# Six input loads with rows of up to 4 KB in place of twelve, in a two-stage feed-forward kernel on eight cores

## The chip, the cores and the metric

One Trainium2 chip, eight cores, each with its own share of the batch and its own copy of the weights; the cores exchange nothing. The metric is the device time of the slowest core, in microseconds (us). Before the change three runs gave 59.29 us in the median (58.99 to 59.61).

## The reference, cut to what matters

```python
def cond(E, y, weight):                   # E: x (16, 256, 256), y: cond_1024 (16, 256), weight (256, 256)
    ys = y / sqrt(256)
    d = rsqrt(einsum('bi,io->bo', ys * ys, weight * weight) + 1e-8)
    return einsum('bsi,io->bso', E * ys[:, None, :], weight) * d[:, None, :]

def ffn(x, k0, k1, k2, s0, s1, s2):       # k0 (512, 1024), k1 (1024, 1024), k2 (1024, 256), all boolean
    dense = lambda k, x: x @ where(k, 1.0, -1.0)
    h = s0 * dense(k0, concatenate([x, -x], axis=-1))
    h = s1 * dense(k1, relu(h) * 2)
    return s2 * dense(k2, relu(h) * 2)

out = x + ffn(cond(x, cond_1024, weight), k0, k1, k2, s0, s1, s2)
```

The first layer sees x and -x, so its two halves of k0 fold into one matrix: k0[top] - k0[bottom], with entries -1, 0 and 1, up to a factor that the scales take.

## The kernel before, in words

Each core has two batches of 256 rows, so 512 columns of activations with the features on the 128 partitions. A feature axis of 256 is KD = 2 tiles of 128, one of 1024 is KH = 8. Activations are kept as a high part (ACT rounds it to fp32r) and a low part (DVE takes the difference), so every layer of the feed-forward part runs each weight tile over both parts.

The order on each engine is written out by hand; engines meet through semaphores, and a DMA raises its semaphore to 16 when all of it has landed. The stages are:

- **Loads**, all issued by SP on one queue in this order: `w0` (L139: the first 128 rows of the weight, the modulation vectors and the scales), `x00` (L140), `w1` (L141), `x01` (L142), `x1` (L143), k0 in two halves (L146), k1 in four quarters (L149), k2 (L150). That is twelve loads. A row of one load on one partition has 1024 bytes (`w0` 1052), from `x1` on 2048.
- **Warm-up** of TensorE: 22 dummy matmuls (L297), a wait for `w0`, 4 more (L300).
- **Modulation and variance**: ACT squares the two halves of the weight (L193), each when it has landed. DVE makes `ys2` and four modulated weight tiles (L223). TensorE sums the variance (L312, four matmuls into two banks), ACT takes the root bank by bank (L199), and DVE makes the factor `demod` from it (L237 to L248) in small operations; POOL has made some scalars for it.
- **Projection** (L304): x times the modulated weight, four fp32 matmuls for each of the two batches. In the trace an fp32 matmul stands as two records, so there are 16. Variance of the first half, projection of batch 0 with the first half of the features, variance of the second half, and then the other projections is TensorE's order.
- **Split** of the projection: ACT writes the high part with the factor (L206), DVE the low part (L260).
- **Layer 0**: DVE folds k0 (L254, one instruction for each of 8 output tiles, 256 columns). It waits for the first half of k0, folds tiles 0 and 1, splits both batches, and then folds tiles 2 to 7. TensorE takes output tiles 0 and 1 batch by batch (L344, 16 matmuls of 256 columns), then tiles 2 to 7 over both batches (L356).
- **Layers 1 and 2** (also L356): POOL turns the bits of k1 and k2 into signed weights (L179, L183). ACT (L212, L215) and DVE (L275, L279) split the sums as they come. L356 has 200 matmuls in all: 24 of layer 0, 128 of layer 1, 48 of layer 2.
- **Output**: DVE adds x (L291), and SP stores three pieces.

Where DVE stands in line matters here, since its instructions run strictly in the order written:

```python
            fold(0)                 # waits for the first half of k0
            fold(1)
            dve.wait_ge(demod_made, 1)
            split_proj(0)
            split_proj(1)
            for m in range(SPLIT_M, KH):
                fold(m)             # fold(4) waits for the second half
```

Of the kernel before, what the change touches and what calls it, by code (L numbers as in the profile page):

```python
# [16 lines left out]
P = 128  # L17
BATCH, SEQ, D = 16, 256, 256
HID = 1024
EPS = 1e-8  # L20
# [4 lines left out]
BANKS = 8  # L25
WAKE = 22, 4
WIDE = P
SPLIT_M = 2
K0_LOADS, K1_LOADS = 2, 4

COND, SCALES = D, D + KD * B
FIRST = SCALES + 3
SMALL = FIRST + (KD - 1) * D

# [4 lines left out]

def build(nc, w0, w1, x00, x01, x1, k0, k1, k2, out):  # L40
    fp32, fp32r, u8, bf16 = mybir.dt.float32, mybir.dt.float32r, mybir.dt.uint8, mybir.dt.bfloat16
# [4 lines left out]
    with ctx:  # L46
# [14 lines left out]
        def w(kt):  # L61
            a = FIRST + (kt - 1) * D if kt else 0
            return small_sb[:, a:a + D]

# [37 lines left out]
        def var_bank(m):  # L102

            return bank[KD * m][:, 0:WIDE]

        def of_tile(t, m):
            return t[:, m * B:(m + 1) * B]

# [5 lines left out]

        w_in, k2_in = [sem(f"w_in{kt}") for kt in range(KD)], sem("k2_in")
        x0_in, x1_in = [sem(f"x0_in{kt}") for kt in range(KD)], sem("x1_in")
        k0_in = [sem(f"k0_in{i}") for i in range(K0_LOADS)]
        k1_in = [sem(f"k1_in{i}") for i in range(K1_LOADS)]
# [17 lines left out]
        @block.sync  # L136
        def _(sp):

            sp.dma_start(small_sb[:, 0:FIRST], w0).then_inc(w_in[0], 16)  # L139
            sp.dma_start(x_sb[:, 0, 0], x00).then_inc(x0_in[0], 16)  # L140
            sp.dma_start(small_sb[:, FIRST:SMALL], w1).then_inc(w_in[1], 16)  # L141
            sp.dma_start(x_sb[:, 0, 1], x01).then_inc(x0_in[1], 16)  # L142
            sp.dma_start(x_sb[:, 1], x1).then_inc(x1_in, 16)  # L143
            n = KH // K0_LOADS
            for i in range(K0_LOADS):
                sp.dma_start(k0_sb[:, i * n:(i + 1) * n], k0[i]).then_inc(k0_in[i], 16)  # L146
            n = KH // K1_LOADS
# [12 lines left out]
        @block.gpsimd  # L160
        def _(pool):
            pool.memset(eps[:], EPS).then_inc(eps_made, 1)
            pool.wait_ge(w_in[0], 16)

# [20 lines left out]
        @block.scalar  # L185
        def _(act):

            act.activation(root[:, 0:1], idle[:, 0:1], ACT.Sqrt).then_inc(root_table, 1)


            for kt in range(KD):
                act.wait_ge(w_in[kt], 16)
                act.activation(w2[:, kt], w(kt), ACT.Square).then_inc(w2_made, 1)  # L193

            act.wait_ge(eps_made, 1)
            act.wait_ge(root_table, 1)
            for m in range(KD):
                act.wait_ge(var_summed, m + 1)
                act.activation(of_tile(root, m), var_bank(m)[:, 0:B], ACT.Sqrt, bias=eps[:]).then_inc(root_made, 1)  # L199


            act.wait_ge(demod_made, 1)
            for b in range(B):
                for m in range(KD):
                    act.wait_ge(proj_done, KD * b + m + 1)
                    act.activation(h0[0][:, m, cols(b)], proj_bank(b, m), ACT.Copy,  # L206
                                   scale=demod[:, m * B + b:m * B + b + 1]).then_inc(h0_high, 1)


            for m in range(KH):  # L210
                act.wait_ge(h1_summed, m + 1)
                act.activation(h1[0][:, m], bank[m][:], ACT.Relu).then_inc(h1_high, 1)  # L212
            for m in range(KH):
                act.wait_ge(h2_summed, m + 1)
                act.activation(h2[0][:, m], bank[m][:], ACT.Relu).then_inc(h2_high, 1)  # L215

        @block.vector
        def _(dve):

            dve.wait_ge(w_in[0], 16)  # L220

            def modulate(b, kt):
# [4 lines left out]
                                     ALU.mult, ALU.mult).then_inc(ys2_made, 1)  # L227
            modulate(0, 0)
            modulate(1, 0)
            dve.wait_ge(w_in[1], 16)  # L230
            modulate(0, 1)
            modulate(1, 1)

            dve.wait_ge(root_made, KD)
            dve.reciprocal(rough[:], root[:]).then_inc(demod_steps, 1)  # L237
            for m in range(KD):
                dve.tensor_scalar(of_tile(var, m), var_bank(m)[:, 0:B], EPS, None, ALU.add).then_inc(var_made, 1)
            dve.wait_ge(demod_steps, 1)  # L240
            dve.wait_ge(var_made, KD)
            dve.wait_ge(gain_steps, 4)
# [7 lines left out]
            def fold(m):  # L250

                if m % (KH // K0_LOADS) == 0:
                    dve.wait_ge(k0_in[m // (KH // K0_LOADS)], 16)
                dve.tensor_tensor(wt0[:, m], k0_sb[:, m, 0], k0_sb[:, m, 1], ALU.subtract).then_inc(wt0_made, 1)  # L254

            def split_proj(b):

                for m in range(KD):
# [3 lines left out]
                                             ALU.mult, ALU.subtract).then_inc(h0_split, 1)  # L262

            fold(0)
            fold(1)
            dve.wait_ge(demod_made, 1)
            split_proj(0)
            split_proj(1)
            for m in range(SPLIT_M, KH):
                fold(m)  # L270
# [23 lines left out]
        def _(pe):  # L294

            for i in range(WAKE[0]):
                pe.matmul(bank[1][:, 0:P], idle, idle, start=True, stop=True)  # L297
            pe.wait_ge(w_in[0], 16)
            for i in range(WAKE[1]):
# [7 lines left out]
            def variance(kt):  # L307
# [3 lines left out]
                for m in range(KD):  # L311
                    mm = pe.matmul(var_bank(m), w2[:, kt, m * P:(m + 1) * P], ys2_wide,  # L312
                                   start=(kt == 0), stop=(kt == KD - 1))
                    if kt == KD - 1:
                        mm.then_inc(var_summed, 1)

            pe.wait_ge(ys2_made, 1)
            variance(0)
            for kt in range(KD):
                pe.wait_ge(x0_in[kt], 16)  # L320
                pe.wait_ge(w_mod_made[0], kt + 1)
                for m in range(KD):
                    mm = project(0, m, kt)
                    if kt == KD - 1:
# [88 lines left out]
```

## Time and profile before

| what | value |
|---|---|
| median of three runs | 59.29 us (58.99 to 59.61) |
| the profiled execution's own time | 59.15 us |
| its span, slowest core (core 4) | 57.4 us, 674 instructions |
| spans of the eight cores | 56.3 to 57.4 us |
| PE busy | 52.7 us (92%) |
| DVE, ACT, POOL busy | 20.0, 14.0, 14.3 us |
| HBM read | 2.63 MB |
| first instruction of the 200 matmuls of L356, core 4 | 12.46 us after the span's start |

The span runs from a core's first to its last instruction; the execution's time has 1.8 us more around it. PE is TensorE's matmuls, PEld its weight loads, SPq the queue of SyncE that issues the DMAs. A duration of a matmul record contains its way through the array, so the distance between two starts, and not the duration, tells how fast they follow each other.

### The profile page before, as it was taken

How to read it: one execution, taken by the hardware profiler on the slowest of the kernel's cores; microseconds unless marked ns; L12 is line 12 of the kernel's file. 1: busy time of each engine (PE TensorE's matmuls, PEld its weight loads, DVE VectorE, ACT ScalarE, POOL GpSimd, SP SyncE). 2: the span in 40 equal slices, each digit the busy share in tenths (PEclk: the TensorE clock that was granted, in tenths of full speed). 3: DMA queues.
4: the chain of work that ended last, by engine and by line, in shares of the span. 5: the costliest groups of instructions: out<-in, count | busy, mean ns of one | idle time of the engine just before them, and what ended most of it. 6: DMA issues, size and time to landing. Idle time of an engine off the chain costs nothing.

```text
span 57.4 us, 674 instructions; the slowest of 8 cores (56.3 to 57.4 us)
## 1 busy us (share of the span) xinstructions
PE 52.7 (92%) x266; PEld 44.2 (77%) x266; DVE 20.0 (35%) x43; ACT 14.0 (24%) x26; POOL 14.3 (25%) x20
## 2 busy tenths in 40 slices
PE   4995799989999999999999999999999999999910
PEld 4992586968888888888888888888888888899900
DVE  0042346999999703104022040120401304051130
ACT  4522346156567104021040120401304003000000
POOL 1071000399999999400000000000000000000000
PEclk9999999999999999999999999999999999999999
DMA  0755999970000000000000000000000000003402
GB/s 0 181 99 100 330 186 273 373 276 14 0 11 0 0 0 0 0 0 0 0 0 0 0 0 0 0 0 0 0 0 11 0 0 0 0 0 112 149 14 91
DMA packets 2290, 3.18 MB, mean 55 GB/s; under 512 B 240, under 2 KB 1264, under 8 KB 2288
## 3 DMA queue, kind: packets, MB, share of 16 engines
q1 hardware_dynamic: 2288, 3.15, 19.5%
q8 instruction: 2, 0.03, 0.2%
HBM read 2.63 MB, written 0.52 MB: 55 GB/s over the span
## 4 chain that ended last, share of the span: by engine, by line
PE 74%; DMA 11%; DVE 6%; SPq 4%; issue 1%
PE bank L356 74%; DMA k_sb<-in_k_dram 11%; DVE h_lo L260 3%; DVE wt L254 2%; DVE y_sb L291 1%; SPq L143 1%; SPq L142 1%; SPq L141 1%; SPq L140 1%; SPq L139 1%
## 5 line engine op out<-in xcount | busy, mean ns | idle before, releaser
L356 PE MATMUL bank<-h_hi,wt 128*128 128x512 f32 (+1 forms) x100 | 23.8, 373 | 0.3 <-DVE wt L254 0.3
L356 PE MATMUL bank<-h_lo,wt 128*128 128x512 f32 (+1 forms) x100 | 23.7, 372 | 0.0
L356 PEld LDWEIGHTS bank<-h_hi,wt 128*128 128x128 f32 x100 | 17.8, 188 | 3.7 <-DVE wt L254 0.5
L356 PEld LDWEIGHTS bank<-h_lo,wt 128*128 128x128 f32 x100 | 17.8, 188 | 3.3
L279 DVE SCALAR_TENSOR_TENSOR h_lo<-bank,h_hi 128x512 fp32r<-128x512 f32 x8 | 5.5, 692 | 23.3 <-ACT h_hi L215 23.3
L179 POOL TENSOR_SCALAR wt<-k_sb,twice_sign,minus_sign 128x1024 fp32r<-128x1024 uint8 x8 | 10.8, 1366 | 6.4 <-DMA k_sb<-in_k_dram 6.4
L215 ACT ACTIVATE h_hi<-bank 128x512 fp32r<-128x512 f32 x8 | 4.8, 598 | 24.2 <-PE bank L356 24.2
L212 ACT ACTIVATE h_hi<-bank 128x512 fp32r<-128x512 f32 x8 | 4.7, 599 | 3.9 <-PE bank L356 2.0
L275 DVE SCALAR_TENSOR_TENSOR h_lo<-bank,h_hi 128x512 fp32r<-128x512 f32 x8 | 4.9, 676 | 0.0
L254 DVE TENSOR_TENSOR wt<-k_sb 128x256 fp32r<-128x256 uint8 x8 | 4.3, 596 | 1.2 <-DMA k_sb<-in_k_dram 1.2
L304 PE MATMUL bank<-x_sb,w_mod 128*128 128x256 f32 x16 | 3.9, 386 | 0.2 <-DMA x_sb<-in_x_dram 0.2
L304 PEld LDWEIGHTS bank<-x_sb,w_mod 128*128 128x128 f32 x16 | 2.9, 190 | 0.7 <-DMA x_sb<-in_x_dram 0.4
L291 DVE SCALAR_TENSOR_TENSOR y_sb<-bank,small_sb,x_sb 128x256 f32<-128x256 f32 (+1 forms) x3 | 1.7, 573 | 4.9 <-PE bank L356 4.9
L297 PE MATMUL bank<-const-bfloat16-1.0 128*128 128x128 bf16 x22 | 2.5, 309 | 0.8 <-PEq L405 0.8
L297 PEld LDWEIGHTS bank<-const-bfloat16-1.0 128*128 128x128 bf16 x22 | 2.3, 143 | 0.7 <-issue 0.7
L312 PE MATMUL bank<-ys,w 128*128 128x128 f32 x8 | 1.5, 308 | 0.8 <-ACT w L193 0.8
L206 ACT ACTIVATE h_hi<-bank,demod 128x256 fp32r<-128x256 f32 x4 | 1.8, 473 | 1.5 <-DVE demod L248 1.0
L312 PEld LDWEIGHTS bank<-ys,w 128*128 128x128 f32 x8 | 1.2, 216 | 1.2 <-ACT w L193 1.2
L183 POOL TENSOR_SCALAR wt<-k_sb 128x2048 fp32r<-128x2048 uint8 x1 | 1.9, 1902 | 0.0
L223 DVE TENSOR_SCALAR w_mod<-small_sb 128x256 f32<-128x256 f32 x4 | 1.2, 350 | 1.9 <-DMA small_sb<-in_w_dram 1.9
L260 DVE SCALAR_TENSOR_TENSOR h_lo<-bank,demod,h_hi 128x256 fp32r<-128x256 f32 x4 | 1.7, 476 | 0.0
L193 ACT ACTIVATE w<-small_sb 128x256 f32<-128x256 f32 x2 | 0.8, 417 | 2.8 <-DMA small_sb<-in_w_dram 2.8
(27 smaller groups left out, 11.4 us busy)
## 6 DMA issues: line engine op xcount, KB each, us to landing
k_sb<-in_k_dram SPq DMA_DIRECT2D x7, 256.0 KB, 7.0
x_sb<-in_x_dram SPq DMA_DIRECT2D x2, 128.0 KB, 3.4
x_sb<-in_x_dram SPq DMA_DIRECT2D x1, 256.0 KB, 5.0
out_dram<-y_sb SPq DMA_DIRECT2D x1, 256.0 KB, 2.2
out_dram<-y_sb SPq DMA_DIRECT2D x2, 128.0 KB, 1.8
small_sb<-in_w_dram SPq DMA_DIRECT2D x1, 131.5 KB, 2.1
small_sb<-in_w_dram SPq DMA_DIRECT2D x1, 128.0 KB, 3.8
```

The costliest lines, as they stand in the source:

```text
L179: pool.tensor_scalar(wt1[:, m], k1_sb[:, m], twice_sign1[:], minus_sign1[:], ALU.mult, ALU.add).then_inc(wt1_made, 1)
L212: act.activation(h1[0][:, m], bank[m][:], ACT.Relu).then_inc(h1_high, 1)
L215: act.activation(h2[0][:, m], bank[m][:], ACT.Relu).then_inc(h2_high, 1)
L254: dve.tensor_tensor(wt0[:, m], k0_sb[:, m, 0], k0_sb[:, m, 1], ALU.subtract).then_inc(wt0_made, 1)
L260: dve.scalar_tensor_tensor(h0[1][:, m, cols(b)], proj_bank(b, m), demod[:, m * B + b:m * B + b + 1], h0[0][:, m, cols(b)].bitcast(fp32), A ...
L275: dve.scalar_tensor_tensor(h1[1][:, m], bank[m][:], 0.0, h1[0][:, m].bitcast(fp32), ALU.max, ALU.subtract).then_inc(h1_split, 1)
L279: dve.scalar_tensor_tensor(h2[1][:, m], bank[m][:], 0.0, h2[0][:, m].bitcast(fp32), ALU.max, ALU.subtract).then_inc(h2_split, 1)
L291: dve.scalar_tensor_tensor(y, sums, s2, res, ALU.mult, ALU.add).then_inc(y_made, 1)
L297: pe.matmul(bank[1][:, 0:P], idle, idle, start=True, stop=True)
L304: return pe.matmul(proj_bank(b, m), w_mod[:, b, kt, m * P:(m + 1) * P], x_sb[:, b, kt], start=(kt == 0), stop=(kt == KD - 1))
L312: mm = pe.matmul(var_bank(m), w2[:, kt, m * P:(m + 1) * P], ys2_wide, start=(kt == 0), stop=(kt == KD - 1))
L356: mm = pe.matmul(sums, weights[kt], h[part][:, kt, a:z], start=(part == 0 and kt == 0), stop=(part == 1 and kt == kts - 1))
```

## The change

Six loads in place of twelve: the whole weight with vectors and scales (`small`, rows of 2076 bytes), the whole x (rows of 4096), the whole k0 (4096), k1 in two halves (4096), k2 (2048). All waits on parts become waits on the whole. The variance sums of both tiles lie in one bank, so root and `var` are one instruction each, and both variance passes stand ahead of all projections, which now run batch by batch. A fold makes two output tiles (512 columns), and the second fold stands between the splits of the two batches. The warm-up has 28 matmuls in place of 22.

```diff
-WAKE = 22, 4
+WAKE = 28, 4
-K0_LOADS, K1_LOADS = 2, 4
+K1_LOADS = 2
...
-            return bank[KD * m][:, 0:WIDE]
+            return bank[0][:, m * WIDE:(m + 1) * WIDE]
...
-            sp.dma_start(small_sb[:, 0:FIRST], w0).then_inc(w_in[0], 16)
-            sp.dma_start(x_sb[:, 0, 0], x00).then_inc(x0_in[0], 16)
-            sp.dma_start(small_sb[:, FIRST:SMALL], w1).then_inc(w_in[1], 16)
-            sp.dma_start(x_sb[:, 0, 1], x01).then_inc(x0_in[1], 16)
-            sp.dma_start(x_sb[:, 1], x1).then_inc(x1_in, 16)
-            n = KH // K0_LOADS
-            for i in range(K0_LOADS):
-                sp.dma_start(k0_sb[:, i * n:(i + 1) * n], k0[i]).then_inc(k0_in[i], 16)
+            sp.dma_start(small_sb[:], small).then_inc(w_in, 16)
+            sp.dma_start(x_sb[:], x).then_inc(x_in, 16)
+            sp.dma_start(k0_sb[:], k0).then_inc(k0_in, 16)
...
-            pool.wait_ge(w_in[0], 16)
+            pool.wait_ge(w_in, 16)
...
+            act.wait_ge(w_in, 16)
             for kt in range(KD):
-                act.wait_ge(w_in[kt], 16)
                 act.activation(w2[:, kt], w(kt), ACT.Square).then_inc(w2_made, 1)
...
-            for m in range(KD):
-                act.wait_ge(var_summed, m + 1)
-                act.activation(of_tile(root, m), var_bank(m)[:, 0:B], ACT.Sqrt, bias=eps[:]).then_inc(root_made, 1)
+            act.wait_ge(var_summed, 1)
+            act.activation(by_tile(root), var_sums, ACT.Sqrt, bias=eps[:]).then_inc(root_made, 1)
...
             modulate(0, 0)
+            modulate(0, 1)
             modulate(1, 0)
-            dve.wait_ge(w_in[1], 16)
-            modulate(0, 1)
             modulate(1, 1)
...
-            for m in range(KD):
-                dve.tensor_scalar(of_tile(var, m), var_bank(m)[:, 0:B], EPS, None, ALU.add).then_inc(var_made, 1)
+            dve.tensor_scalar(by_tile(var), var_sums, EPS, None, ALU.add).then_inc(var_made, 1)
...
             def fold(m):
-                if m % (KH // K0_LOADS) == 0:
-                    dve.wait_ge(k0_in[m // (KH // K0_LOADS)], 16)
-                dve.tensor_tensor(wt0[:, m], k0_sb[:, m, 0], k0_sb[:, m, 1], ALU.subtract).then_inc(wt0_made, 1)
+                dve.tensor_tensor(wt0[:, m:m + 2], k0_sb[:, m:m + 2, 0], k0_sb[:, m:m + 2, 1],
+                                  ALU.subtract).then_inc(wt0_made, 2)
...
+            dve.wait_ge(k0_in, 16)
             fold(0)
-            fold(1)
             dve.wait_ge(demod_made, 1)
             split_proj(0)
+            fold(2)
             split_proj(1)
-            for m in range(SPLIT_M, KH):
+            for m in range(4, KH, 2):
                 fold(m)
...
             pe.wait_ge(ys2_made, 1)
-            variance(0)
             for kt in range(KD):
-                pe.wait_ge(x0_in[kt], 16)
-                pe.wait_ge(w_mod_made[0], kt + 1)
-                for m in range(KD):
-                    mm = project(0, m, kt)
-                    if kt == KD - 1:
-                        mm.then_inc(proj_done, 1)
-                if kt + 1 < KD:
-                    variance(kt + 1)
-            pe.wait_ge(x1_in, 16)
-            pe.wait_ge(w_mod_made[1], KD)
-            for m in range(KD):
-                for kt in range(KD):
-                    mm = project(1, m, kt)
-                mm.then_inc(proj_done, 1)
+                variance(kt)
+            pe.wait_ge(x_in, 16)
+            for b in range(B):
+                pe.wait_ge(w_mod_made[b], KD)
+                for m in range(KD):
+                    for kt in range(KD):
+                        mm = project(b, m, kt)
+                    mm.then_inc(proj_done, 1)
```

## Rows read from the trace of the kernel before

**Rows 1.** Span of the core with the shortest one, mean granted clock.

```profile
core 2: 56.3 us, clock 1.000
```

**Rows 2.** Chain that ended last, core 4: start us, length us, what.

```profile
3.04 6.07 DMA k_sb<-in_k_dram
...
9.89 1.57 DVE h_lo L260 x4
11.46 0.95 DVE wt L254
...
12.46 42.23 PE bank L356 x200
```

**Rows 3.** TensorE in order of time, core 2: start us, us busy, group [idle before].

```profile
6.92 2.86 PE L304 MATMUL bank<-x_sb,w_mod 128*128 128x256 f32 x12 [0.26 <-DMA x_sb<-in_x_dram]
9.43 0.83 PE L344 MATMUL bank<-h_hi,wt 128*128 128x256 f32 x4
...
11.53 0.63 PE L356 MATMUL bank<-h_hi,wt 128*128 128x512 f32 x2
```

**Rows 4.** Stretches of core 4: busy per engine, PEclk, DMA share, GB/s last.

```profile
1.50:3.00 1.50, 1.50 (x17) 1.50 (x16) 0.15 (x2) 0.86 (x3) 0.10 (x1) 1.00 0.83 180
3.00:5.50 2.50, 2.14 (x15) 1.68 (x12) 0.60 (x4) 0.32 (x2) 1.25 (x6) 1.00 0.51 96
5.50:9.00 3.50, 2.87 (x14) 2.45 (x15) 1.38 (x9) 1.75 (x6) 0.00 (x0) 1.00 1.01 251
9.00:12.50 3.50, 3.24 (x21) 2.45 (x19) 3.37 (x8) 1.21 (x3) 1.57 (x2) 1.00 0.95 328
```

**Rows 5.** Loads of L143 and L146, core 4: issue durations; time from issue to landing.

```profile
L143 SPq DMA_DIRECT2D x_sb<-in_x_dram x1: 432/432/432, 2.6 to 2.6; - x1
DMA to landing us min/median/max: 5.0/5.0/5.0
...
L146 SPq DMA_DIRECT2D k_sb<-in_k_dram x2: 432/432/432, 3.0 to 3.5; - x2
DMA to landing us min/median/max: 6.1/6.6/7.1
```

**Rows 6.** The two k0 loads of L146 on core 1: issue to landing.

```profile
DMA to landing us min/median/max: 4.8/5.2/5.7
```

**Rows 7.** The load `x00` of L140 on core 4: issue to landing.

```profile
L140 SPq DMA_DIRECT2D x_sb<-in_x_dram x1: 418/418/418, 1.2 to 1.2; - x1
DMA to landing us min/median/max: 2.1/2.1/2.1
```

**Rows 8.** DVE around the first folds, core 4, in order of time.

```profile
7.76 0.16 DVE L248 SCALAR_TENSOR_TENSOR demod<-step_b,rough_gain 128x4 f32<-128x4 f32 x1
9.13 0.76 DVE L254 TENSOR_TENSOR wt<-k_sb 128x256 fp32r<-128x256 uint8 x2 [1.21 <-DMA k_sb<-in_k_dram]
9.81 1.65 DVE L260 SCALAR_TENSOR_TENSOR h_lo<-bank,demod,h_hi 128x256 fp32r<-128x256 f32 x4
```

**Rows 9.** All folds of L254 on core 4: ns min/median/max, first and last start.

```profile
L254 DVE TENSOR_TENSOR wt<-k_sb x8: 412/416/1256, 9.1 to 14.5; 128x256 fp32r<-128x256 uint8 x8
```

**Rows 10.** Squares, root, warm-up, k1 conversion on core 4, in order of time.

```profile
0.76 2.51 PE L297 MATMUL bank<-const-bfloat16-1.0 128*128 128x128 bf16 x22 [0.76 <-PEq L405]
...
5.45 0.42 ACT L193 ACTIVATE w<-small_sb 128x256 f32<-128x256 f32 x1 [2.18 <-DMA small_sb<-in_w_dram]
...
5.92 0.71 PE L312 MATMUL bank<-ys,w 128*128 128x128 f32 x4 [0.78 <-ACT w L193]
...
6.53 0.42 ACT L199 ACTIVATE root<-bank,eps 128x2 f32<-128x2 f32 x2 [0.67 <-PE bank L312]
...
10.93 9.64 POOL L179 TENSOR_SCALAR wt<-k_sb,twice_sign,minus_sign 128x1024 fp32r<-128x1024 uint8 x7 [6.42 <-DMA k_sb<-in_k_dram]
```

**Rows 11.** Projections of L304 on core 3 before 6.9 us: ns, first and last start.

```profile
L304 PE MATMUL bank<-x_sb,w_mod x4: 524/634/634, 5.3 to 6.6; 128*128 128x256 f32 x4
```

**Rows 12.** ACT's high parts L206 on core 4: ns, starts.

```profile
L206 ACT ACTIVATE h_hi<-bank,demod x4: 467/475/476, 8.0 to 9.7; 128x256 fp32r<-128x256 f32 x4
```

More of the change, by code:

```diff
@@ L25, with build @@
 BANKS = 8
-WAKE = 22, 4
+WAKE = 28, 4
 WIDE = P
 SPLIT_M = 2
-K0_LOADS, K1_LOADS = 2, 4
-COND, SCALES = D, D + KD * B
-FIRST = SCALES + 3
-SMALL = FIRST + (KD - 1) * D
+K1_LOADS = 2
+COND = KD * D
+SCALES = COND + KD * B
+SMALL = SCALES + 3
 PIECES = [(0, 0, ROWS), (1, 0, SEQ), (1, SEQ, ROWS)]
-def build(nc, w0, w1, x00, x01, x1, k0, k1, k2, out):
+def build(nc, small, x, k0, k1, k2, out):
     fp32, fp32r, u8, bf16 = mybir.dt.float32, mybir.dt.float32r, mybir.dt.uint8, mybir.dt.bfloat16
@@ L61, in w @@
         def w(kt):
-            a = FIRST + (kt - 1) * D if kt else 0
-            return small_sb[:, a:a + D]
+            return small_sb[:, kt * D:(kt + 1) * D]
         def cond(b, kt):
@@ L102, in var_bank, with by_tile @@
         def var_bank(m):
-            return bank[KD * m][:, 0:WIDE]
-        def of_tile(t, m):
-            return t[:, m * B:(m + 1) * B]
+            return bank[0][:, m * WIDE:(m + 1) * WIDE]
+        var_sums = bank[0][:, 0:KD * WIDE].rearrange("p (m w) -> p m w", m=KD)[:, :, 0:B]
+        def by_tile(t):
+            return t.rearrange("p (m b) -> p m b", m=KD)
         def cols(b):
@@ L113, in by_batch @@
             return t.rearrange("p (b s) -> p b s", b=B)
-        w_in, k2_in = [sem(f"w_in{kt}") for kt in range(KD)], sem("k2_in")
-        x0_in, x1_in = [sem(f"x0_in{kt}") for kt in range(KD)], sem("x1_in")
-        k0_in = [sem(f"k0_in{i}") for i in range(K0_LOADS)]
+        w_in, k2_in = sem("w_in"), sem("k2_in")
+        x_in = sem("x_in")
+        k0_in = sem("k0_in")
         k1_in = [sem(f"k1_in{i}") for i in range(K1_LOADS)]
@@ L218, in _ @@
         def _(dve):
-            dve.wait_ge(w_in[0], 16)
+            dve.wait_ge(w_in, 16)
             def modulate(b, kt):
@@ L228, in _ @@
             modulate(0, 0)
+            modulate(0, 1)
             modulate(1, 0)
-            dve.wait_ge(w_in[1], 16)
-            modulate(0, 1)
             modulate(1, 1)
-            dve.wait_ge(root_made, KD)
+            dve.wait_ge(root_made, 1)
             dve.reciprocal(rough[:], root[:]).then_inc(demod_steps, 1)
-            for m in range(KD):
-                dve.tensor_scalar(of_tile(var, m), var_bank(m)[:, 0:B], EPS, None, ALU.add).then_inc(var_made, 1)
+            dve.tensor_scalar(by_tile(var), var_sums, EPS, None, ALU.add).then_inc(var_made, 1)
             dve.wait_ge(demod_steps, 1)
-            dve.wait_ge(var_made, KD)
+            dve.wait_ge(var_made, 1)
             dve.wait_ge(gain_steps, 4)
@@ L297, in _ @@
                 pe.matmul(bank[1][:, 0:P], idle, idle, start=True, stop=True)
-            pe.wait_ge(w_in[0], 16)
+            pe.wait_ge(w_in, 16)
             for i in range(WAKE[1]):
@@ L312, in variance @@
                     mm = pe.matmul(var_bank(m), w2[:, kt, m * P:(m + 1) * P], ys2_wide,
-                                   start=(kt == 0), stop=(kt == KD - 1))
-                    if kt == KD - 1:
-                        mm.then_inc(var_summed, 1)
+                                   start=(kt == 0 and m == 0), stop=(kt == KD - 1), skip_group_check=True)
+                if kt == KD - 1:
+                    mm.then_inc(var_summed, 1)
             pe.wait_ge(ys2_made, 1)
-            variance(0)
             for kt in range(KD):
-                pe.wait_ge(x0_in[kt], 16)
-                pe.wait_ge(w_mod_made[0], kt + 1)
+                variance(kt)
+            pe.wait_ge(x_in, 16)
+            for b in range(B):
+                pe.wait_ge(w_mod_made[b], KD)
                 for m in range(KD):
-                    mm = project(0, m, kt)
-                    if kt == KD - 1:
-                        mm.then_inc(proj_done, 1)
-                if kt + 1 < KD:
-                    variance(kt + 1)
-            pe.wait_ge(x1_in, 16)
-            pe.wait_ge(w_mod_made[1], KD)
-            for m in range(KD):
-                for kt in range(KD):
-                    mm = project(1, m, kt)
-                mm.then_inc(proj_done, 1)
+                    for kt in range(KD):
+                        mm = project(b, m, kt)
+                    mm.then_inc(proj_done, 1)
             for b in range(B):
@@ L396 @@
     scales = np.broadcast_to(scales, (P, 3))
-    k0 = np.asarray(L0_ffn_k0).reshape(2, KD, P, K0_LOADS, KH // K0_LOADS, P).transpose(3, 2, 4, 0, 1, 5)
+    k0 = np.asarray(L0_ffn_k0).reshape(2, KD, P, KH, P).transpose(2, 3, 0, 1, 4)
     k1 = np.asarray(L0_ffn_k1).reshape(KH, P, K1_LOADS, KH // K1_LOADS, P).transpose(2, 1, 3, 0, 4)
     k2 = np.asarray(L0_ffn_k2).reshape(KH, P, D).transpose(1, 0, 2)
-    cores = [{"w0": np.concatenate([weight[:, :D], conds[c], scales], axis=1), "w1": weight[:, D:],
-              "x00": xs[c, :, 0, 0], "x01": xs[c, :, 0, 1], "x1": xs[c, :, 1], "k0": k0, "k1": k1, "k2": k2}
+    cores = [{"small": np.concatenate([weight, conds[c], scales], axis=1),
+              "x": xs[c], "k0": k0, "k1": k1, "k2": k2}
              for c in range(CORES)]
```

## The prediction

> **What bounds the kernel now.** I read the chain of waits of the slowest core (core 4, span 57.4) first. From 12.46 us on it is one block of 200 matmuls in 42.23 us, with only the last addition and the stores behind it [rows 2]. Nothing in the change touches that block, so the change is worth what it does to the block's start, on the core where that is latest. The core with the shortest span started its block at 11.53 [rows 3], 0.93 earlier, and its span is 1.1 shorter [rows 1]: the start explains nearly all of the difference between cores.
>
> Two chains end in that start. On core 4 the last link is the first half of k0, in at 3.04 + 6.07 = 9.11; DVE, which waits for it, then needs two folds (9.13 to 9.81), four low parts to 11.46 and one more fold to 12.41 [rows 2, 8]: landing plus 3.35. On core 2 it is x: 12 projection records from 6.92 on, 16 matmuls of L344 from 9.43, the block at 11.53 [rows 3]. Both begin with a load, so the table of stretches comes next. Core 4 moved 180, 96, 251 and 328 GB/s in four stretches [rows 4]. The queue was not short of work in the weak one: x1 and both halves of k0 were issued by 4 us [rows 5].
>
> **The change, part by part.** I write X for the time x is in, K for that of the whole k0, and Y for the block's start (now 12.46).
>
> *From X to Y.* The 12 records on core 2 follow each other every (9.43 - 6.92) / 12 = 0.209 us, and L344 takes 11.53 - 9.43 = 2.10 [rows 3]. Before, four of the 16 records ran ahead of the last x. Now all wait for X: 16 x 0.209 + 0.04 + 2.10 gives Y = X + 5.5. The four high parts of ACT at 0.48 each [rows 12] keep step with the projections, one every 0.84 us.
>
> *From K to Y.* DVE now waits for all of k0 ahead of the first fold, and the low parts queue behind that wait; TensorE needs them for L344. A 512-column fold isn't in the trace: it lies between the second of two old folds (0.76 - 0.42 = 0.34) [rows 8, 9] and the pair that it replaces, which occupied 0.68 (9.13 to 9.81) [rows 8]. I take 0.68, since the columns are the same. So: 0.02 to start + 0.68 + two low parts 0.78 + second fold 0.68 + two low parts 0.79 (the four took 1.57 [rows 2]) + 0.04 to TensorE + the last two matmuls of L344 at 2.10 / 16 = 0.13 each. That is 3.2, and Y = K + 3.2. The third tile's fold, now inside this chain, no longer stands behind it; that saves the 0.95 [rows 2] and puts 0.68 back. If POOL's conversion of k1 runs beside it, it may cost up to 2 x 1.256 [rows 9]. POOL started 1.8 us after the first half of k0 [rows 2, 10] and will start after a later load, so I put nothing in for that, and 0.5 into the range.
>
> *The weights.* One load of 0.27 MB stands where `w0` and `x00` stood, which were in by 1.2 + 2.1 = 3.3 [rows 7]. Squares: 3.3 + 2 x 0.42 = 4.1 [rows 10]. Warm-up: 22 records start every (0.76 + 2.51 - 0.31 - 0.76) / 21, or 0.105; 28 and the 4 behind them end near 4.2. The variance has eight records; four filled 0.71 less the last one's way out [rows 10], some 0.11 apart, and twice that at half the clock, so they end at 5.1 to 5.9. The root is one instruction in place of two (-0.2), `var` likewise; with 7.92 - 6.63 = 1.3 from variance to factor [rows 8, 10] the factor is made by 6.1 to 7.0, ahead of the first finished projection. Hidden by X, unless X is under 5.1 to 5.9: then this is the bound. POOL's scalars and DVE's four modulations, behind the same load, are hidden by the same cover.
>
> *SP and k1, k2.* There are six issues fewer: k0 goes out third, when x's issue is over (1.2 + 0.42 = 1.6), and not at 3.0 [rows 5, 7]. That is worth nothing by itself while earlier bytes fill the queue. k1's first half brings 0.26 MB more before POOL may begin, about 0.8 us at 328 GB/s; layer 1 starts 24 matmuls after Y (24 / 200 x 42.23 = 5.1 us [rows 2]), and that hides it.
>
> *When X and K fall.* This is the unknown term. By 3.0 us the bytes of the weights (0.27 MB) are moved [rows 4]; x and k0 are 0.524 MB each.
> - Slow end: bytes land as they did. X is the landing of x1, 2.6 + 5.0 = 7.6, and K that of k0's second half, 3.5 + 7.1 = 10.6 [rows 5].
> - Fast end: 328 GB/s [rows 4] from 3.0 and the 0.3 us of `x00` between byte count and landing: X = 4.9, K = 6.5.
> - What I take: 251 GB/s, the rate of the stretch from 5.5 to 9.0. It is nearest because rows of 2 KB ran there, with the hold-ups of the start still in it; the weak stretch carried rows of 1 KB, which the change does away with. So x is moved by 3.0 + 0.524 / 0.251 = 5.1, k0 by 7.2. To that comes the distance between bytes moved and landed: by rows 4 the bytes up to x1 (0.79 MB) were through at 6.6, 1.0 before it landed, those up to k0's end (1.31 MB) at 8.7, 1.9 before; this was core 4, and on core 1 the same half landed at 3.5 + 5.7 = 9.2, only 0.5 after core 4's count [rows 6]. With 1.0 and, between the two cores, 1.4, X = 6.1 and K = 8.6.
>
> Sum: Y = max(6.1 + 5.5, 8.6 + 3.2) = 11.8, 0.66 earlier. The profiled execution took 59.15, so 58.5; that execution lay 0.14 below the median of 59.29. A measurement tells about 1% (0.6 us) from no change.
>
> **The rivals.**
>
> *One load is in when its last row is in* (slower). Nothing makes the early rate better; DVE then waits for 1.31 MB where it waited for 1.05. Place: DVE ahead of its first fold. It decides from K = 9.25 on (9.25 + 3.2 = 12.46); at 10.6, Y = 13.8 and the time 60.5. For it: the stretch of 251 GB/s had 2 KB rows and still lost a quarter against 328, and the two halves of k0 landed 1.5 us apart [rows 5]. Against: that needs the weak stretch to have nothing to do with its many small loads.
>
> *All loads at full rate* (faster). X and K at the fast end; the weights bound: projections from 5.1 to 5.9, Y = 10.6 to 11.4, 57.7 in the middle. For it: 328 GB/s over 3.5 us is in the trace with the same queue. Against: no stretch before 9 us comes near. The Trainium skill, "DMA: Bandwidth & Descriptors", section "Rules for kernel authors", says to join many small transfers into one large one, which by itself would lead here.
>
> *TensorE still at its lower clock when x lands* (slower). On core 3 the first four projection records started (6.6 - 5.3) / 3 = 0.43 apart [rows 11], those of core 2 from 6.9 on 0.209 [rows 3]; that is the step between 1.2 and 2.4 GHz, though the granted clock reads 1.00 for whole spans [rows 1]. Now TensorE has nothing to do from the variance's end to X. If eight of the 16 records run at 0.43, Y = 11.6 + 1.8 = 13.4, time 60.1. It decides from four such records on. Against: six more warm-up matmuls. The Trainium skill, "TensorE: Matmul & The Clock Gate", section "Why this matters for your kernels", warns of idle gaps between matmul bursts for this reason, a rule that speaks against putting all variance first; the trace agrees as far as TensorE does start out at half its later pace [rows 3, 11].
>
> *Half of it* (no change): k0 with the distance of 1.9 on some core, K = 9.1, Y = 12.3, 59.0.
>
> **How the numbers follow.** Forecast 0.36 (its own range, K from 8.2 to 9.1: 58.3 to 59.0), full rate 0.16, half 0.18, last row 0.18, lower clock 0.12. Faster by over 1% means under 58.7: all of full rate and two thirds of the forecast, 0.40. Within 1%: the rest of the forecast, half, a little of last row: 0.31. Slower: 0.29. The range takes in full rate but its best part and the slower cases up to the last row's time: 57.6 to 60.4.
>
> **What would show it.** The block of L356 keeps 42.2 us. In the stretch from 3.0 to 5.5 more than 200 GB/s says that the small loads made the weak stretch; about 100 says they didn't, and that the first rival holds. DVE's first fold tells K: under 9.25 on the slowest core, or wrong. Core 4's kind of chain (load, folds, low parts) should remain the last on most cores, with 3.2 from K to Y. Projection records 0.43 apart after X would show the clock. The forecast is wrong in its mechanism if the block starts earlier while K and X don't.

## The result: slower, and the profile after

The changed kernel took **61.17 us** in the median of four runs (60.93 to 62.84). The kernel before, beside it on the same chip, took 59.45 (58.99 to 60.29). The ratio is 1.031, with a 95% interval of 1.016 to 1.047: slower, by an amount that these runs leave open. (This ratio leaves out the runs marked as slow, 62.84 and 60.95 after and 60.29 before; the medians of all runs give 1.029.)

Look at the spans of the cores first, and not at the mean. These are three of the eight cores of the profiled execution, which took 62.84 us; the five that are left out lie between 57.1 and 57.7.

```profile
core 1: 61.1 us, clock 0.944
...
core 4: 57.4 us, clock 1.000
...
core 7: 56.3 us, clock 1.000
```

One core is 3.4 us longer than any other, and its granted clock is lower. In each of the other three runs (61.38, 60.95, 60.93) one to three cores stand out in the same way, each time other ones: 59.1 to 59.6 us at 0.965 to 0.971, beside 58.0 at most for the rest. The time is that of the slowest core, so one such core in eight is enough.

The chain of waits of core 1 (start us, length us, what):

```profile
1.16 6.70 DMA x_sb<-in_x_dram
7.86 0.04 issue
7.90 6.65 PE bank L297 x16
14.55 1.91 PE bank L330 x16
16.47 41.95 PE bank L342 x200
```

and the same chain of core 4, whose clock reads 1.000:

```profile
1.16 5.96 DMA x_sb<-in_x_dram
7.12 0.04 issue
7.16 3.72 PE bank L297 x16
10.88 1.91 PE bank L330 x16
12.80 41.95 PE bank L342 x200
```

Line numbers have moved: L297 are now the projections, L330 the first two tiles of layer 0, L342 the block of 200 matmuls. The steps are the same and the block takes 41.95 us in both. The two chains differ in two places: x landed 0.74 us later on core 1, and its 16 projections took 6.65 us in place of 3.72. Before, the block's first record started at 12.46 on the slowest core [rows 2]; here it starts at 16.30 on core 1 and at 12.63 on core 4. (The chain counts the block from 16.47 and 12.80, since it gives each moment to one step only.)

TensorE of core 1 in order of time (start us, us busy, line, group, idle before it and what ended it):

```profile
4.39 1.13 PE L305 MATMUL bank<-ys,w 128*128 128x128 f32 x8
7.90 6.65 PE L297 MATMUL bank<-x_sb,w_mod 128*128 128x256 f32 x16 [2.38 <-DMA x_sb<-in_x_dram]
...
16.30 0.63 PE L342 MATMUL bank<-h_hi,wt 128*128 128x512 f32 x2
```

Stretches of core 1 (us; busy time and instructions of PE, PEld, DVE, ACT, POOL; PEclk; DMA share; GB/s):

```profile
3.60:5.50 1.90, 1.75 (x15) 1.24 (x13) 1.22 (x5) 0.72 (x2) 1.34 (x6) 1.00 0.94 73
5.50:7.05 1.55, 0.02 (x1) 0.00 (x0) 0.75 (x6) 0.26 (x1) 0.00 (x0) 1.00 1.01 278
7.05:7.90 0.85, 0.00 (x0) 0.00 (x0) 0.00 (x0) 0.00 (x0) 0.00 (x0) 0.50 1.04 246
7.90:13.87 5.97, 5.97 (x14) 4.75 (x15) 2.82 (x4) 1.39 (x3) 2.79 (x3) 0.50 0.66 235
13.87:16.50 2.63, 2.63 (x20) 2.55 (x20) 1.95 (x4) 0.62 (x3) 2.63 (x3) 1.00 0.00 0
```

The variance, all of it now ahead of the projections, ran at the fast pace (eight records in 1.13 us) and ended at 5.52. Then TensorE had nothing to do until x was in. From 7.05 on the column PEclk reads 0.50, the lower of the two levels (1.2 of 2.4 GHz), still with no work there; it stays until 13.87, over 14 of the 16 projection records. So on core 1 the clock **fell on an engine that had already been at full speed and then sat idle**. On core 4 the pause was 1.57 us, and its projections kept the full pace.

Where the bytes went, in the stretches up to the landing of x on core 0 (same columns):

```profile
0.70:3.00 2.30, 2.24 (x22) 2.27 (x23) 0.00 (x0) 1.49 (x2) 0.10 (x1) 1.00 0.48 132
3.00:5.50 2.50, 2.50 (x21) 2.50 (x18) 1.22 (x5) 0.72 (x2) 1.34 (x6) 1.00 1.13 234
5.50:7.10 1.60, 0.27 (x3) 0.08 (x1) 0.76 (x6) 0.26 (x1) 0.00 (x0) 1.00 0.76 218
```

The sum is 0.30 + 0.585 + 0.35 = 1.24 MB by 7.1, when x landed. Weights and x are 0.79 MB. Some 0.45 MB of the loads behind x on the same queue, of which k0 was issued first, 0.4 us after x, had therefore moved before the last of x was in. On core 1 the same sum up to 7.86 is 1.21 MB.

DVE's four folds on core 4 (ns min/median/max, first and last start):

```profile
L245 DVE TENSOR_TENSOR wt<-k_sb x4: 679/687/908, 9.3 to 12.9; 128x512 fp32r<-128x512 uint8 x4
```

### The profile page after: what moved, and what is told of

Read it like the earlier page. It is cut to its first block, busy times and chain, and to the rows that moved or that the text cites. A ratio compares the mean times of both kernels' runs of the same rounds, so it can differ in the third digit from the quotient of the medians.

```text
span 61.1 us, 673 instructions; the slowest of 8 cores (56.3 to 61.1 us)
## 1 busy us (share of the span) xinstructions
PE 55.1 (90%) x272; PEld 46.5 (76%) x272; DVE 20.0 (33%) x38; ACT 13.8 (23%) x25; POOL 14.3 (23%) x20
## 4 chain that ended last, share of the span: by engine, by line
PE 83%; DMA 11%; DVE 1%; SPq 1%; issue 0%
PE bank L342 69%; DMA x_sb<-in_x_dram 11%; PE bank L297 11%; PE bank L330 3%; DVE y_sb L284 1%; SPq L140 1%
## 5 line engine op out<-in xcount | busy, mean ns | idle before, releaser
L342 PE MATMUL bank<-h_hi,wt 128*128 128x512 f32 (+1 forms) x100 | 23.7, 372 | 0.0
L342 PE MATMUL bank<-h_lo,wt 128*128 128x512 f32 (+1 forms) x100 | 23.7, 372 | 0.0
L342 PEld LDWEIGHTS bank<-h_lo,wt 128*128 128x128 f32 x100 | 17.8, 188 | 3.3
L342 PEld LDWEIGHTS bank<-h_hi,wt 128*128 128x128 f32 x100 | 17.8, 188 | 3.3
L297 PE MATMUL bank<-x_sb,w_mod 128*128 128x256 f32 x16 | 6.7, 602 | 2.4 <-DMA x_sb<-in_x_dram 2.4
L297 PEld LDWEIGHTS bank<-x_sb,w_mod 128*128 128x128 f32 x16 | 5.0, 320 | 3.8 <-DMA x_sb<-in_x_dram 2.6
L245 DVE TENSOR_TENSOR wt<-k_sb 128x512 fp32r<-128x512 uint8 x4 | 3.9, 1003 | 2.4 <-DMA k_sb<-in_k_dram 2.4
L290 PE MATMUL bank<-const-bfloat16-1.0 128*128 128x128 bf16 x28 | 3.1, 309 | 0.8 <-PEq L391 0.8
L290 PEld LDWEIGHTS bank<-const-bfloat16-1.0 128*128 128x128 bf16 x28 | 2.9, 149 | 0.7 <-issue 0.7
L330 PE MATMUL bank<-h_hi,wt 128*128 128x256 f32 x8 | 1.5, 306 | 0.0
L330 PE MATMUL bank<-h_lo,wt 128*128 128x256 f32 x8 | 1.3, 283 | 0.0
```

Of the source, the lines that this page charges most:

```text
L245: dve.tensor_tensor(wt0[:, m:m + 2], k0_sb[:, m:m + 2, 0], k0_sb[:, m:m + 2, 1], ALU.subtract).then_inc(wt0_made, 2)
L297: return pe.matmul(proj_bank(b, m), w_mod[:, b, kt, m * P:(m + 1) * P], x_sb[:, b, kt], start=(kt == 0), stop=(kt == KD - 1))
L330: mm = pe.matmul(bank[m][:, cols(b)], wt0[:, m, kt], h0[part][:, kt, cols(b)], start=(part == 0 and kt == 0), stop=(part == 1 and kt == KD ...
L342: mm = pe.matmul(sums, weights[kt], h[part][:, kt, a:z], start=(part == 0 and kt == 0), stop=(part == 1 and kt == kts - 1))
```

## The experiments

The theory after these readings: the pause of TensorE between the variance and a late, undivided x lets the clock fall on a core or two. The rivals: x, or k0, simply lands late, whatever the clock does; or TensorE's new order is to blame, not the load. `e1_fill` to `e4_x_after_k0` share one set of runs of the kernel before, `e2r_x_by_batch` to `e7_fill10` another, `e8_halves_wake36` to `e10_old_order` a third, and `e11_before_wake30` has its own. The sets ran on different chips, and the changed kernel itself was not run again beside them, so between sets the ratios to the kernel before are safer than the times.

### Fill the pause with work: `e1_fill`

```diff
+            for i in range(24):
+                pe.matmul(bank[1][:, 0:P], idle, idle, start=True, stop=True)
             pe.wait_ge(x_in, 16)
```

> The changed kernel with 24 more dummy matmuls between the last variance matmul and the wait for x. Clock theory (TensorE, idle until x is in, falls to half its clock on some core and runs the projections at half pace): no core shows a granted clock under 0.99, the spread of spans shrinks to about 56.3 to 57.8 us, the time comes to 59.5 to 60.0 (0.97 to 0.98 of the changed kernel's 61.17), x lands when it did (6.0 to 7.9). Theory that x is late as a whole and that this alone is the loss: time stays at 61.0 to 61.5. Theory that k0 as a whole is the loss: the same, 61.0 to 61.5.

Measured: 59.83 us (59.53 to 60.98), ratio to before 1.012 (1.006 to 1.018). No core's mean clock was under 0.992 in any of the four runs. Three of the four runs are 0.96 us or more under the fastest of the changed kernel (60.93); in the fourth, one core took 59.2 us at 0.997. The loads are untouched, and the theory that x or k0 alone is the loss asked for 61.0 to 61.5, so the clock theory is borne out. The filler was too long, though: its matmuls ended after x had landed on every core (projections from 6.48 to 8.01), latest on cores 3 and 5, where the variance ahead of it took 2.04 and 2.05 us. That is part of the 1.2% that is left.

### The right size of filler: `e7_fill10`

The same with `range(10)`.

> The changed kernel with 10 dummy matmuls in place of 24 ahead of the wait for x (0.56 us and not 1.35). Clock theory, if so little is enough: no core falls, and since the dummies end before x is in on nearly every core (with 24 they ended later on all eight, at 6.4 to 8.0), the block starts at X + 5.5: time 59.0 to 59.5. If it isn't enough: on some run one core at 0.97, 60.5 to 61.2. If the lateness of x alone had cost the 1.2% that 24 dummies leave over: 59.8 again.

Measured: **59.58 us** (59.23 to 60.77, ten runs), ratio 1.008 (1.004 to 1.012). TensorE of core 4 in order of time:

```profile
4.45 1.55 PE L305 MATMUL bank<-ys,w 128*128 128x128 f32 x8
5.83 0.74 PE L314 MATMUL bank<-const-bfloat16-1.0 128*128 128x128 bf16 x10
7.10 3.72 PE L297 MATMUL bank<-x_sb,w_mod 128*128 128x256 f32 x16 [0.53 <-DMA x_sb<-in_x_dram]
```

The pause has shrunk from 1.57 to 0.53 us, and the filler ended before x came on every core of this profile. Projections started at 6.43 to 7.61 and took 3.72 us on all eight. So of a loss of 3.1% against before, 2.3% (some 1.4 us) is the clock's; the medians themselves differ by 61.17 - 59.58 = 1.6 us. The same comes out of the changed kernel's own runs: with the cores under 0.98 left out, the slowest of the rest had 57.7, 57.9, 58.0 and 57.9 us, which with the 1.75 around the span is 59.4 to 59.8. What is left against before, 0.8%, goes with the late x: the chain of this profile's slowest core, core 6, runs through x, in at 7.57, and no slow pace is on it. In two of the ten runs a core took 58.7 or 59.0 us at 1.000; neither was profiled.

### k0 in two loads again: `e3_k0_halves`

```diff
-            sp.dma_start(k0_sb[:], k0).then_inc(k0_in, 16)
+            n = KH // K0_LOADS
+            for i in range(K0_LOADS):
+                sp.dma_start(k0_sb[:, i * n:(i + 1) * n], k0[i]).then_inc(k0_in[i], 16)
...
+                if m % (KH // K0_LOADS) == 0:
+                    dve.wait_ge(k0_in[m // (KH // K0_LOADS)], 16)
...
-            dve.wait_ge(k0_in, 16)
             fold(0)
```

> The changed kernel with k0 in two loads of 0.26 MB (rows of 2 KB), folds 0 and 2 waiting for the first half, 4 and 6 for the second. Clock theory, and the theory that x is late: no change, 61.0 to 61.5, with the clock lost on a core as often as before. Theory that k0 as a whole is the loss: the first fold starts about 1 us earlier and the time falls by 0.7 to 1.0, to 60.2 to 60.5.

Measured: 60.16 us (59.07 to 60.92), ratio 1.004 (0.996 to 1.013). The median is what the theory that k0 is the loss asked for (60.2 to 60.5), but it hides two cases. In the runs of 60.84 and 60.92 us a core or two lost clock (58.8 to 59.1 us at 0.965 to 0.971); in those of 59.49 and 59.07 none did. In the profile of the first, x landed at 7.1 on core 1 after a pause of 1.48 us, and its projections took 5.41 us:

```profile
7.13 5.41 PE L300 MATMUL bank<-x_sb,w_mod 128*128 128x256 f32 x16 [1.48 <-DMA x_sb<-in_x_dram]
```

Halving k0 does not take the fall away; four runs cannot say whether it makes it rarer.

### Make x later: `e4_x_after_k0`

```diff
             sp.dma_start(small_sb[:], small).then_inc(w_in, 16)
-            sp.dma_start(x_sb[:], x).then_inc(x_in, 16)
             sp.dma_start(k0_sb[:], k0).then_inc(k0_in, 16)
+            sp.dma_start(x_sb[:], x).then_inc(x_in, 16)
```

> The changed kernel with the load of x issued behind that of k0, so x lands at 8.0 to 9.2, about 1.3 us later, and TensorE idles for some 3 us. Clock theory: most cores, and not one of eight, show a granted clock of 0.94 to 0.97; the block of 200 matmuls starts at 8.7 + 6.7 + 2.1 = 17.5 on the slowest core, time 63.5 to 64.5. Theory that x is late as a whole, without the clock: 1.3 us more than the changed kernel, 62.3 to 62.6, granted clocks spread as they were.

Measured: 64.12 us (63.82 to 64.36), ratio 1.086 (1.080 to 1.092). x landed at 7.8 to 9.2, and six of eight cores of the profile show a mean clock of 0.945 to 0.972. Core 5, the slowest, in stretches:

```profile
5.38:7.00 1.62, 0.00 (x1) 0.00 (x0) 0.77 (x7) 0.26 (x1) 0.00 (x0) 1.00 0.97 250
7.00:8.00 1.00, 0.00 (x0) 0.00 (x0) 0.68 (x1) 0.00 (x0) 0.00 (x0) 0.80 1.06 238
8.00:9.29 1.29, 0.00 (x0) 0.00 (x0) 0.00 (x0) 0.00 (x0) 0.00 (x0) 0.50 0.98 318
```

With longer pauses more cores fall. Core 6 took 60.6 us although its clock reads 1.000. Its records follow each other at half pace from the variance (2.05 us) until 13.0, so its clock had not yet risen; the next experiment shows that loss again. Core 2 sat idle for 1.76 us and kept its clock, so the length of the pause alone does not tell which core falls:

```profile
8.10 3.72 PE L297 MATMUL bank<-x_sb,w_mod 128*128 128x256 f32 x16 [1.76 <-DMA x_sb<-in_x_dram]
```

### The later x, with filler: `e6_x_after_k0_fill`

`e4_x_after_k0` with 54 filler matmuls ahead of the wait for x.

> The kernel with x behind k0, and 54 dummy matmuls (about 3 us at the higher clock) between the variance and the wait for x. Clock theory: no core under 0.99, projection records 0.21 apart on all cores, block start = 9.2 + 5.5 = 14.7 on the slowest core, time 61.2 to 61.8, so 2.3 to 2.9 under the same kernel without the dummies (64.1). Without a clock effect, or with one that has nothing to do with idling: 64 again.

Measured: 63.18 us (61.93 to 63.27). No mean clock was under 0.994, so the fall is gone here too, but only 0.9 us (2.2 in the best run) came back, where 2.3 to 2.9 were expected. In the run of 61.93 us all spans lay between 58.8 and 60.1. In the profiled one, core 0 took 61.4:

```profile
5.12 2.05 PE L305 MATMUL bank<-ys,w 128*128 128x128 f32 x8
6.96 4.34 PE L314 MATMUL bank<-const-bfloat16-1.0 128*128 128x128 bf16 x54
11.13 3.67 PE L297 MATMUL bank<-x_sb,w_mod 128*128 128x256 f32 x16
```

Here even the variance needed 2.05 us, against 1.13 on core 1 of the changed kernel: this core's clock **rose late**, the filler crept along with it, and now the filler held up the projections. The column of the granted clock reads 1.00 for this core, so a late first rise is told from the spacing of the records alone.

### x in two loads by batch: `e2_x_by_batch` and its repeat

```diff
-            sp.dma_start(x_sb[:], x).then_inc(x_in, 16)
+            sp.dma_start(x_sb[:, 0], x0).then_inc(x_in[0], 16)
+            sp.dma_start(x_sb[:, 1], x1).then_inc(x_in[1], 16)
...
-            pe.wait_ge(x_in, 16)
             for b in range(B):
+                pe.wait_ge(x_in[b], 16)
                 pe.wait_ge(w_mod_made[b], KD)
```

> The changed kernel with x in two loads by batch (rows of 2 KB), each batch's projections waiting for its own load. Clock theory: TensorE gets work some 1.5 us earlier, at 5.0 to 6.0, so its idle stretch shrinks to under 1 us and no core falls to half the clock; time 59.3 to 59.8. Theory that x is late as a whole: the block of 200 matmuls starts up to 1.7 us earlier (8 of the 16 projection records run ahead of the second load), until k0 bounds it; time 59.5 to 60. Theory that k0 as a whole is the loss: no change, 61.0 to 61.5. What tells the first two apart is the granted clock by core in each run, and the run with the dummy matmuls.

Measured: 65.66 us, which says nothing of the edit: all five runs, and three of the seven of the kernel before beside them, had cores at a mean clock of 0.84 (spans of 61.9 to 64.0 us), where the falls above leave 0.94 to 0.97. It was run again as `e2r_x_by_batch`.

> The changed kernel with x in two loads by batch, once more: in the first go the kernel before was itself at 64.5 to 65.0 us in three of its runs, so that comparison says nothing. Clock theory: projections start at 5.3 to 6.5, no core falls to half the clock, the block of 200 matmuls starts at 12.0 to 12.5 on all cores, now bound by the whole of k0 (K + 3.2); time 59.0 to 59.5, the same as the kernel before. Theory that only the lateness of x matters: the same place, since the block starts 0.1 to 0.8 us earlier than without a falling clock, so 60.4 to 60.9.

Measured: 59.75 us (59.38 to 60.63, ten runs), ratio 1.010 (1.005 to 1.015). No mean clock was under 0.992, though in three of the ten runs a core took 58.5 to 58.8 us. The chain of core 4 now runs through k0:

```profile
2.09 7.38 DMA k_sb<-in_k_dram
...
9.56 0.70 DVE wt L246
...
12.98 41.95 PE bank L343 x200
```

Landing 9.47, first record of the block 12.82: 3.35 later. On all eight cores the projections took at most 3.9 us, or two bursts with 0.39 us between them, and TensorE then waited for the first fold. Half of x in hand keeps TensorE at work and its clock up, and then the whole of k0 is what comes last.

### Both split: `e5_x_batch_k0_halves`

The edits of `e2_x_by_batch` and `e3_k0_halves` together.

> The changed kernel with x in two loads by batch and k0 in two halves. Clock theory: no core falls; the wait for the whole k0 that bounds the run with x by batch goes too; x's second half in at 6.5 to 7.3, first half of k0 at 7.2 to 8.0; block start = max(X1 + 1.7 + 2.1, K0 + 3.2) = 10.5 to 11.3, time 57.9 to 58.4, faster than the kernel before by 1.5 to 2.5%. If the loads cost more for being more of them (they land as late as in the kernel before): 59.0 to 59.5.

Measured: 60.04 us (58.26, 59.69, 60.39, 60.52), beside 59.41 for the kernel before; 57.9 to 58.4 was expected. In the run of 58.26 all cores lie between 55.8 and 56.5 us. In the others one or two stand out, in the profile core 4:

```profile
4.90 2.04 PE L309 MATMUL bank<-ys,w 128*128 128x128 f32 x8
6.73 4.60 PE L301 MATMUL bank<-x_sb,w_mod 128*128 128x256 f32 x16
...
13.08 0.63 PE L346 MATMUL bank<-h_hi,wt 128*128 128x512 f32 x2
```

That is the late rise of `e6_x_after_k0_fill` again. The other seven started their block at 11.07 to 11.91.

### Less warm-up: `e9_wake22`

```diff
-WAKE = 28, 4
+WAKE = 22, 4
```

> The changed kernel with the warm-up back at 22 matmuls. Clock theory: the idle stretch ahead of x is the same, so the clock still falls on a core in many runs, and the warm-up now ends 0.6 us earlier, which leaves a gap ahead of the weights and a later rise on some cores: 61.0 to 62.0. If the six more warm-up matmuls had done the harm (the clock rises too early): no core falls, 59.0 to 59.5.

Measured: 61.98 us (61.61 to 62.33), ratio 1.051 (1.044 to 1.058). Mean clocks stay at 0.993 or more; core 0 shows why it is slow all the same:

```profile
4.40 0.61 PE L293 MATMUL bank<-const-bfloat16-1.0 128*128 128x128 bf16 x4 [1.14 <-DMA small_sb<-in_small_dram]
4.94 2.04 PE L305 MATMUL bank<-ys,w 128*128 128x128 f32 x8
7.39 5.94 PE L297 MATMUL bank<-x_sb,w_mod 128*128 128x256 f32 x16 [0.41 <-DMA x_sb<-in_x_dram]
```

A pause of 1.14 us ahead of the weights, a variance at half pace, and nearly all projections too. All eight cores have such a pause (0.55 to 1.14 us) and such a variance (2.04 or 2.05 us). So the loss here is the late rise, and not the fall that I expected. The six added warm-up matmuls of the change look worth keeping: the ratio is 1.051 without them and 1.031 with them, in two sets whose intervals just touch.

### The old order with the new loads: `e10_old_order`

```diff
-            for kt in range(KD):
-                variance(kt)
+            variance(0)
             pe.wait_ge(x_in, 16)
-            for b in range(B):
-                pe.wait_ge(w_mod_made[b], KD)
+            for kt in range(KD):
+                pe.wait_ge(w_mod_made[0], kt + 1)
                 for m in range(KD):
-                    for kt in range(KD):
-                        mm = project(b, m, kt)
-                    mm.then_inc(proj_done, 1)
+                    mm = project(0, m, kt)
...
+                if kt + 1 < KD:
+                    variance(kt + 1)
...
```

> The changed kernel (whole loads) with TensorE's old order: variance of the first half, wait for x, projection of batch 0 with the first half of the features, variance of the second half, the other projections. If x as a whole makes the idle stretch: it begins 0.5 us earlier and is longer, the clock falls on a core as often or more often, and the factor comes later too; 61.5 to 63. If it is the variance put ahead that makes it: no core falls, 59.3 to 60.

Measured: 62.56 us (62.33 to 63.15), 1.061 times the 58.97 of the kernel before beside it, where the changed kernel had 1.031. TensorE of core 4, the slowest of the profile, in order of time:

```profile
6.92 2.07 PE L297 MATMUL bank<-x_sb,w_mod 128*128 128x256 f32 x4 [1.17 <-DMA x_sb<-in_x_dram]
8.78 1.06 PE L305 MATMUL bank<-ys,w 128*128 128x128 f32 x4
9.64 4.43 PE L297 MATMUL bank<-x_sb,w_mod 128*128 128x256 f32 x12
```

With x undivided the old order only moves half of the variance behind the wait, and the pause before it begins earlier. Cores 3 and 6 fell (0.971). Core 4 reads 1.000, but its records are at half pace from the variance until 13.0: a late first rise again. The rival that blames the order asked for no fall and 59.3 to 60, so it is out; given this load, the new order looks the better one.

### The splits and an unbroken warm-up: `e8_halves_wake36`

`e5_x_batch_k0_halves` with 36 warm-up matmuls, none of them behind the wait for the weights:

```diff
-WAKE = 28, 4
+WAKE = 36, 0
```

> x in two loads by batch, k0 in two halves, and the warm-up as 36 matmuls in one burst that ends at 4.6 us, so that TensorE has no gap between warm-up and variance. In the run without this change the block of 200 matmuls started at 11.1 to 11.9 on seven cores and at 13.1 on the one whose clock rose only at 8.7. Clock theory: with the gap closed the clock rises by 7 us on every core, the block starts at 11.2 to 11.8, time 58.1 to 58.5 in nearly every run, 1 to 2% faster than the kernel before. If the late rise has nothing to do with the gap: one core at 58 us or more in about half of the runs, times of 59.7 to 60.5 among them. If the longer warm-up delays variance and projections more than it gains: 58.6 to 59.0 in all runs.

Measured: **58.75 us** (58.21 to 58.92, twelve runs), beside 58.97 for the kernel before (58.40 to 59.85, seventeen runs); ratio 0.997 (0.994 to 1.000). No core stands out in any of the twelve. TensorE of core 4, the fastest:

```profile
0.76 3.66 PE L294 MATMUL bank<-const-bfloat16-1.0 128*128 128x128 bf16 x36 [0.76 <-PEq L395]
4.41 1.13 PE L309 MATMUL bank<-ys,w 128*128 128x128 f32 x8
5.38 3.62 PE L301 MATMUL bank<-x_sb,w_mod 128*128 128x256 f32 x16
```

On this core there is no pause left from the first warm-up to the last projection. The slowest core, 57.1 us, waited 0.41 us for the second half of x, in at 8.61. Against `e5_x_batch_k0_halves` the late rise is gone. Against before the gain is a third of a per cent, within the 1% that tells nothing, and a narrower spread.

### The same cure for the kernel before: `e11_before_wake30`

The kernel before with `WAKE = 30, 4` in place of `22, 4`.

> The kernel before with 30 warm-up matmuls in place of 22, so that the warm-up ends at 3.9 and not at 3.3 and the gap ahead of the weights (0.5 us on some cores) is closed. Clock theory: the late rise that puts one core at 57.6 to 58.4 us in about a third of the runs of the kernel before becomes rarer; the best runs stay at 58.6 to 59.1, as k0 and x set the block's start there. If the gap has nothing to do with it: as many such runs as in the kernel before. If the longer warm-up delays the variance on the path: 0.2 to 0.5 us more in the best runs.

Measured: 58.95 us (58.48 to 59.45, twelve runs); before beside it 59.15 (58.47 to 60.73, seventeen runs); ratio 1.002 (0.998 to 1.006). No faster where nothing is late, but one of twelve runs has a core above 57.4 us, against eight of seventeen.

## Why the prediction was wrong

**The sum on the profiled execution.** Forecast: x in at 6.1, block 5.5 later at 11.6, or at 11.8 by k0. Core 1: x in at 7.86, block 8.44 later at 16.30. So 7.86 - 6.1 = 1.76 us come from the load and 8.44 - 5.5 = 2.94 from the clock: the term 16 x 0.209 = 3.3 us for the projections took 6.30 (7.90 to 14.20). Two steps failed, then, when x lands and the pace at which TensorE meets it. Without the second the change would still have been no gain (59.4 to 59.8 us, by the cores that kept their clock), so the first alone undoes the forecast, and the second takes the time past 60.4, the end of the stated range.

**The term that was mis-sized: when x lands.** I took 6.1; the eight cores had 6.0 to 7.9, seven of them 6.8 or later. Two parts of that step failed.
- *The rate.* I took 251 GB/s from 3.0 us on. In the stretch from 3.0 to 5.5 the cores had 234, 131, 122, 206, 124, 201, 157 and 274, against 96 on core 4 before [rows 4]. By my own test, over 200 says that the small loads made the weak stretch, and about 100 that they didn't; half the cores passed. Longer rows or fewer loads raised the early rate, by 18% on the core that gained least (111 to 131, core 1), to more than double on the one that gained most (114 to 274, core 7).
- *The order of the bytes.* I counted all early bytes as x's, and priced k0's earlier issue at nothing "while earlier bytes fill the queue". Core 0 moved 0.89 MB by 5.5, more than weights and x together, and x still landed at 7.1: 0.45 MB of later loads went in between. In the prediction's terms, its 1.0 us from bytes moved to landed came out at 2.0 (0.79 MB were through at 5.1). That k0 delayed x this way is read from counts of bytes; a k0 issued later was not tried.

The Trainium skill, "DMA: Bandwidth & Descriptors", section "Rules for kernel authors", has the rule weighed before, to join small transfers. As to bandwidth the trace agrees, 122 to 274 GB/s for 94 to 120 over the eight cores. But a joined load is in only when its last byte is, and the first work on x before could start on 0.13 MB of it.

**The rival that came true, with too small a chance and in another form.** "TensorE still at its lower clock when x lands" had the right place, the pause from the variance's end to x, and the right sign: records about 0.42 apart after x (6.65 us for 16). Two things in it were wrong. It assumed a clock that had not yet risen; on core 1 it had risen and fell in the pause. And it put half of the 16 records at the lower pace, 1.8 us; on core 1 it was 14 of 16, 2.9 us. (The form it had in mind, a clock that rises late, is what `e9_wake22` and core 4 of `e10_old_order` show.) The 1.8 would do for the cores at 0.97, whose spans were some 1.7 us longer. The chance of 0.12 was read off as if for one core, but the slowest of eight counts, and all four runs had at least one. The Trainium skill, "TensorE: Matmul & The Clock Gate", section "Why this matters for your kernels", warns of idle gaps between bursts of matmuls; `e7_fill10` agrees, with 1.4 to 1.6 us back for ten matmuls that compute nothing.

**What held.** The block kept its length (41.95 us; 42.23 in [rows 2]). From x to block it is 5.5 us on the cores that kept their clock (core 4: 7.12 to 12.63; core 0: 7.10 to 12.60). k0 landed at 8.0 to 9.25 where 8.6 was forecast; the 512-column fold took 0.687 us where 0.68 was; from k0 to block it was 3.35 in `e2r_x_by_batch` where 3.2 was (the terms of that sum add up to 3.25). Squares, root and modulation stayed hidden.

**What fell with it.** That core 4's kind of chain would remain the last on most cores: on seven of eight the chain runs through x, and on core 7, where x came at 6.0, through the weights. k0 cost 0.3 us on core 6 (block 5.8 us after x) and nothing elsewhere, though DVE's first fold began at 9.3 on cores 4 and 6, a shade over the 9.25 that was my limit. On core 1, the slowest, it began at 9.21: that test passed where the forecast failed, since it watched k0 and the chain ran through x. The rival "one load is in when its last row is in" was right in its mechanism and had it at the wrong load: it looked at k0 and DVE, and x and TensorE paid.

**What stays open.** Which core falls, in which run: core 2 of `e4_x_after_k0` kept its clock over a pause of 1.76 us, core 1 of `e3_k0_halves` lost it over one of 1.48. Nor is it known how much of the 0.8% left in `e7_fill10` is k0's share of the queue.

## What to carry to other kernels

Joining loads moves the first moment of use to the last byte; ask for each joined load which engine could have started on a part, and what it does meanwhile. If that engine is TensorE, the wait may be paid twice, since the burst behind a pause can run at half the clock, and with eight cores it is enough that one does. So keep small matmuls running up to the data, or the data coming in parts, and read the clock and span of every core ahead of any average.

## What the runs showed that was not expected

- **The fall comes soon and lasts.** On core 1 the variance ended at 5.52 and 0.50 stood in the record from 7.05, for 6.82 us, six of them with TensorE at work without a break. Nor need it come in the pause itself: on core 1 of `e3_k0_halves` the column still read 1.00 when the projections began at 7.13 and 0.50 from 7.6 on, and on core 0 of `e4_x_after_k0`, which began at 9.11, it read 0.50 from 10.0 on. Both had resumed work at the full pace by then.
- **The first rise differs from core to core.** Variance of the same eight records took 1.13 us on one core and 2.05 on another. Pauses of 0.45, 0.68 and 1.14 us ahead of the weights stood before slow ones, but one of 0.73 before a fast one (core 0 of `e7_fill10`), and core 3 of the changed kernel took 2.02 with no pause ahead. In the kernel before, the cores of 57.7 to 58.9 us in eight of seventeen runs, all but one at 0.995 or more, look like the same thing; they were not profiled, and what speaks for it is that `e11_before_wake30`, with a longer warm-up, has one in twelve.
- **Filler is cheap at full clock, dear below it.** The 24 small matmuls of `e1_fill` follow each other every 0.059 us, 1.35 us from the first to the last; the warm-up's, at the lower clock, every 0.105, and filler at that pace holds up the work behind it.
